# Attention and feed-forward block on eight cores: V projection ahead of the first score tile, bias projection at tick 21, GpSimd waiting during the first norm, and another list of transfers

## The diff under test

It moves work and takes some away; what is computed stays the same.

- TensorE: the four V blocks, in ticks 6 to 9 before, stand ahead of tile 0 (two, in place of two fillers) and in ticks 0 and 1. The bias projection goes from tick 10 to tick 21. The fillers of four chunks in ticks 1 and 10 are dropped. The fillers at the start are 12 (8 before), those during the norm 3 (6 before), and a short one follows each half of the transposes.
- GpSimd: after a few memsets it waits until the first norm is done; then come the biases of q and k, the split of the band line, and all eight fills of the bias table (two of them were ScalarE's), between the other setup work. The sum of x and the bias projection stands after the third pair's shift, the FFN weights after the fifth's.
- ScalarE scales the weights of q, which GpSimd did, and fills no table.
- Transfers: each load of the band table is one transfer of long rows (three before), the query constants one (two before), without a wait for a memset; the weights of the output projection and of the FFN are loaded later.

```diff
-WARM_START, WARM_NORM, WARM_STACKS, WARM_FIRST_TILE, WARM_FFN = 8, 6, 2, 2, 13
+WARM_START, WARM_NORM, WARM_STACKS, WARM_FFN = 12, 3, 2, 13
-SELECT_TICK, V_TICK, PROJ_BIAS_TICK = 2, 6, 10
+SELECT_TICK, EARLY_V, V_COPY_TICK, PROJ_BIAS_TICK = 2, 2, 9, 21
-V_TICKS = range(V_TICK, V_TICK + NB)
+V_TICKS = range(0, NB - EARLY_V)
...
             def load_band(first, end):
-                for part in range(PARTS):
-                    sp.dma_start(band_tab[CHUNK * part:CHUNK * (part + 1), first:end, :], bass.AP(
-                        band_line_dram.tensor, (part * HEADS + first) * BAND_LINE,
-                        [[1, CHUNK], [BAND_LINE, end - first], [1, BAND]])).then_inc(band_loaded[int(first > 0)], 16)
+                count = (end - first) * BAND_LINE - CHUNK
+                sp.dma_start(band_tab[:, first * BAND_LINE:first * BAND_LINE + count], bass.AP(
+                    band_line_dram.tensor, first * BAND_LINE, [[HEADS * BAND_LINE, PARTS], [1, CHUNK], [1, count]])
+                             ).then_inc(band_loaded[int(first > 0)], 16)
...
-            sp.wait_ge(q_zeroed, 1)
-            for a in range(2):
-                sp.dma_start(q_stack[CONST_ROW:EXP_ROWS, a::2, :].bitcast(U16), bass.AP(
-                    qconst.tensor, a * LEN, [[2 * LEN, 2 * CONSTS], [0, PAIRS], [1, LEN]])).then_inc(q_const_loaded, 16)
+            sp.dma_start(q_stack[CONST_ROW:EXP_ROWS, :, :].bitcast(U16), bass.AP(
+                qconst.tensor, 0, [[2 * LEN, 2 * CONSTS], [0, PAIRS], [1, 2 * LEN]])).then_inc(q_const_loaded, 16)
...
             load_band(GH, HEADS)
-            sp.dma_start(wo_packed[:, :, :], wo_rows).then_inc(wo_loaded, 16)
-            sp.dma_start(w_sb[:, FR:FV + 1, :], weights[:, FR:FV + 1, :]).then_inc(ffn_loaded, 16)
...
                 load_shift(p)
+                if p == FIRST_LOADED:
+                    sp.dma_start(w_sb[:, FR:FV + 1, :], weights[:, FR:FV + 1, :]).then_inc(ffn_loaded, 16)
+                elif p == FIRST_LOADED + 1:
+                    sp.dma_start(wo_packed[:, :, :], wo_rows).then_inc(wo_loaded, 16)
...
+            def project_v(blk):
+                mm = pe.matmul(ps_out[:, blk * DIM:(blk + 1) * DIM], xn_t[:, blk * P:(blk + 1) * P],
+                               w_sb[:, WV, :], start=True, stop=True)
+                if blk == NB - 1:
+                    mm.then_inc(v_projected, 1)
...
                 if blk % HALF_NB == HALF_NB - 1:
                     mm.then_inc(xn_transposed, 1)
+                    keep_warm(ps_max[0][:, 0:HALF], 1)
...
-            keep_warm(spare_bank, WARM_FIRST_TILE)
+            pe.wait_ge(wv_loaded, 32)
+            for blk in range(EARLY_V):
+                project_v(blk)
             for t in range(TICKS):
...
-                if 1 <= t < FIRST_EXPS[0] and t not in SELECT_TICKS and t not in V_TICKS:
-                    keep_warm_chunks(spare_bank)
                 if t in V_TICKS:
-                    blk = t - V_TICK
-                    pe.wait_ge(wv_loaded, 32)
-                    mm = pe.matmul(ps_out[:, blk * DIM:(blk + 1) * DIM], xn_t[:, blk * P:(blk + 1) * P],
-                                   w_sb[:, WV, :], start=True, stop=True)
-                    if blk == NB - 1:
-                        mm.then_inc(v_projected, 1)
+                    project_v(EARLY_V + t)
                 if t == PROJ_BIAS_TICK:
                     pe.wait_ge(bias_ready, 1)
+                    pe.wait_ge(shift_placed, 4)
...
             nc.scalar.activation(near_bias[:, :], ps_exp[0][:, 1, 0:HEADS], ACT.Copy).then_inc(near_copied, 1)
+            act.wait_ge(wqk_loaded, 16)
+            nc.scalar.activation(w_sb[:, WQ, :], w_sb[:, WQ, :], ACT.Copy, scale=float(HD) ** -0.5).then_inc(wq_scaled, 1)
             nc.scalar.activation(band_f[:, :], line_ps, ACT.Copy).then_inc(band_copied, 1)
-            act.wait_ge(near_copied, 1)
-            for p in range(ACT_FILLS):
-                tab, near = near_columns(p)
-                nc.scalar.activation(tab, near, ACT.Copy).then_inc(tab_filled, 1)
```

## What the kernel has to compute

```python
# x (8, 512, 128); 16 heads of 8; all float32
h = layernorm(x)
q, k, v = (heads(h @ w + b) for w, b in ((wq, bq), (wk, bk), (wv, bv)))
scores = q @ k.T / sqrt(8) + rel_bias[bucket(key - query)]     # 32 buckets
x = x + merge(softmax(scores) @ v) @ wo + bo

h = layernorm(x)
h_prev = h shifted by one position along the sequence, zero first
r = sigmoid((mu_r * h + (1 - mu_r) * h_prev) @ W_r.T)
kk = relu((mu_k * h + (1 - mu_k) * h_prev) @ W_k.T) ** 2
y = x + r * (kk @ W_v.T)
```

## The kernel as it stood

| | before |
|---|---|
| median of 3 runs (lowest to highest) | 93.8 us (93.72 to 95.03) |
| the profiled execution: time, span of its slowest core | 93.17 us, 91.4 us |
| spans of the eight cores | 89.8 to 91.4 us |
| TensorE busy | 83.2 us (91%) |
| VectorE busy | 69.7 us (76%) |
| ScalarE busy | 59.1 us (65%) |
| GpSimd busy | 28.6 us (31%) |
| granted TensorE clock in all 40 slices | 0.9 or more |

### Profiler output for the unedited kernel

One profiled execution on the slowest core, in us unless ns is written; L12 is line 12 of the kernel. 1 busy time (PEld: TensorE's weight loads), 2 busy tenths in 40 slices (PEclk: granted clock), 3 DMA queues, 4 the chain that ended last, 5 costly groups with the idle time before them and its releaser, 6 DMA issues.

```text
span 91.4 us, 3015 instructions; the slowest of 8 cores (89.8 to 91.4 us)
## 1 busy us (share of the span) xinstructions
PE 83.2 (91%) x1224; PEld 47.9 (52%) x1224; DVE 69.7 (76%) x212; ACT 59.1 (65%) x92; POOL 28.6 (31%) x60
## 2 busy tenths in 40 slices
PE   5989899999999899999998999998999999999900
PEld 2233644445635334487534676444684798647800
DVE  4488098998599998989999989999656309884640
ACT  0476492466859998479895598976769940098500
POOL 7998968991071010045013110105100500000000
PEclk9999999999999999999999999999999999999999
DMA  2950855883699879540351460100100000000011
GB/s 52 188 116 10 79 153 121 56 171 78 51 157 318 164 166 227 91 81 22 89 46 27 91 45 8 25 11 5 25 11 0 7 0 0 0 0 0 7 57 61
DMA packets 8957, 6.44 MB, mean 70 GB/s; under 512 B 2829, under 2 KB 8846, under 8 KB 8942
## 3 DMA queue, kind: packets, MB, share of 16 engines
q1 hardware_dynamic: 8606, 6.03, 36.0%
q10 hardware_dynamic: 336, 0.20, 0.7%
HBM read 4.60 MB, written 1.48 MB: 67 GB/s over the span
## 4 chain that ended last, share of the span: by engine, by line
PE 58%; DVE 26%; DMA 4%; ACT 3%; issue 3%; POOL 0%; DVEq 0%; SPq 0%
DVE ps_max L1043 16%; PE ps_max L582 11%; PE ps_out L670 9%; PE ps_exp L635 8%; DMA rb_sb<-rel_bias 4%; PE ps_exp L642 3%; PE ps_max L543 3%; PE ps_exp L559 3%; ACT probs L849 2%; PE ps_max L809 2%; DVE maxes L1043 2%; PE ps_misc L670 2%; PE ps_out L762 2%; PE ps_max L679 2%; PE ps_exp L553 2%
## 5 line engine op out<-in xcount | busy, mean ns | idle before, releaser
L1043 DVE CUSTOM_DVE_ANT_0 ps_max<-ps_max,bias_tab 128x512 f32<-128x512 f32 x64 | 42.8, 712 | 3.3 <-PE ps_max L582 2.2
L849 ACT ACTIVATE probs<-ps_exp 128x1024 f32<-128x1024 f32 x32 | 32.5, 1024 | 9.5 <-PE ps_exp L642 9.2
L582 PE MATMUL ps_max<-k_stack,q_stack 96*32 96x512 bf16 x256 | 27.4, 384 | 1.3 <-DVE maxes L1043 1.0
L635 PE MATMUL ps_exp<-q_stack,k_stack 116*32 116x512 bf16 x256 | 26.7, 381 | 0.3 <-ACT probs L849 0.3
L642 PE MATMUL ps_exp<-band_tab,bc_bits 96*32 96x128 bf16 (+4 forms) x256 | 19.5, 240 | 0.0
L670 PE MATMUL ps_out<-probs,v_sb 128*32 128x256 f32 (+1 forms) x200 | 18.5, 404 | 0.0
L582 PEld LDWEIGHTS ps_max<-k_stack,q_stack 96*32 96x32 bf16 x256 | 7.7, 93 | 13.8 <-DVE maxes L1043 8.8
L642 PEld LDWEIGHTS ps_exp<-band_tab,bc_bits 96*32 96x32 bf16 x256 | 9.5, 97 | 3.4
L635 PEld LDWEIGHTS ps_exp<-q_stack,k_stack 116*32 116x32 bf16 x256 | 9.3, 95 | 3.5 <-ACT probs L849 1.3
L1244 POOL CAST shift_parts<-maxes 128x8 bf16<-128x8 f32 x8 | 1.5, 189 | 26.7 <-issue 16.1
L1043 DVE DVE_READ_ACCUMULATOR2_ANT maxes<- 128x1 f32 x64 | 9.0, 141 | 0.0
(11 more groups left out here) (143 smaller groups left out, 114.3 us busy)
## 6 DMA issues: line engine op xcount, KB each, us to landing
bias_tab<-bias_line_dram SPq DMA_DIRECT2D x8, 128.0 KB, 5.2
k_stack<-k_image SPq DMA_DIRECT2D x6, 96.0 KB, 3.2
q_stack<-q_image SPq DMA_DIRECT2D x12, 48.0 KB, 2.0
band_tab<-band_line_dram SPq DMA_DIRECT2D x3, 180.0 KB, 5.0
q_stack<-qconst SPq DMA_DIRECT2D x2, 144.0 KB
w_sb<-weights SPq DMA_DIRECT2D x2, 128.0 KB, 3.3
y<-y_sb SPq DMA_DIRECT2D x2, 128.0 KB, 2.2
k_image<-parts SPq DMA_DIRECT2D x1, 192.0 KB, 5.0
```

Of the source, the lines that this page charges most:

```text
L582: mm = pe.matmul(ps_max[n % 2][c * CHUNK:(c + 1) * CHUNK, :], q_stack[0:MAX_ROWS, 2 * p + a, first:first + CHUNK], k_stack[0:MAX_ROWS, p, ...
L635: pe.matmul(ps_exp[e % 2][c * CHUNK:(c + 1) * CHUNK, a, :], k_stack[0:EXP_ROWS, p, first:first + CHUNK], q_stack[0:EXP_ROWS, 2 * p + a, :] ...
L849: nc.scalar.activation(probs[g % 2][:, p % 2, :, kb, :], ps_exp[e % 2][:, :, :], ACT.Exp).then_inc(exped, 1)
L1043: nc.vector.tensor_tensor_reduce(ps_max[n % 2][:, :], ps_max[n % 2][:, :], window, 1.0, -3.0e38, ALU.add, ALU.max, maxes[p % 2][:, a, qb:q ...
```

## A guess before measuring

The prediction took TensorE's program order to bound the kernel where the change acts. It summed -0.5 us for the head, -0.1 for the ticks and some 0.1 more for smaller waits to 93.1 us, range 91.8 to 94.1 us.

## Measured

The kernel now needs 7.7% more time.

The change made the kernel slower: 101.78 us (median of 4 runs, 100.62 to 102.2) against 93.94 us for the kernel before (4 runs, 93.72 to 95.03). The ratio is 1.077, with a 95% interval of 1.063 to 1.091.

What follows compares the result with a forecast made beforehand.

Steps and rivals of the forecast that it cites:

- the first one: Where the change acts, TensorE's program order sets the end; the chain of waits stays on TensorE almost unbroken, 4.8 to 25 us.
- The V weights landing late: Ahead of tile 0: bias line stored and read back over 1 us later, V weights late, no early clock; 94.5 us.
- The head: Before the transposes: fillers, not the norm, release them; an earlier upper clock, with the norm ready, gains 0.5 us on average.
- The ticks: Tiles of scores: moved V blocks cost time, ticks 6 to 10 gain, the bias projection returns; net about -0.1 us.
- Two V blocks in ticks 0 and 1: At the first tiles of scores: the two V blocks moved there add about 0.6 us.
- The freed ticks 6 to 10: Ticks 6 to 10 lose four V blocks, chunk fillers and the bias projection; tile 11 comes about 0.95 us sooner.
- come back in full at tick 21: At tick 21: the bias projection's 0.83 us returns, in a stretch where TensorE is busy 11.93 of 12 us.

## Looking back

### Why the prediction was wrong

It said 93.1 us, in a range of 91.8 to 94.1 us, by a sum of TensorE's work. The kernel took 101.78 us. The step that failed is the first one, that TensorE's program order sets the end where the change acts. It rested on the chain of waits up to 25 us; from 38.34 to 44.92 us a transfer set the end.

**The main cause was left out of the sum.** The band table (the relative bias that TensorE adds to the transposed scores) was put at nothing in the sum, without a reason, though each of its two loads went from three transfers to one. That one edit, made alone in the kernel before, took it from 93.14 to 101.78 us, and undoing it alone in the changed kernel took that from 101.78 to 95.82 us. The second load of the table, 606 KB issued at 26.73 us, ran on three DMA engines, the last of which had landed at 43.85 us; from 36 to 40 us just 18% of the 16 engines' time was in use. The shares of later transfers that fell to the same three engines had to wait: the bias table took 12.9 us to land, its last three landings each some 0.9 us behind one of the band table's, and the rows of maxima for the third pair of heads, 4 KB, took 6.54 us. The scores of that pair, and TensorE with them, waited for these rows until 44.92 us, 4.6 us of it idle, and the granted clock was 0.50, the level of 1.2 GHz, from 44 to 50 us. Together that put the kernel 7.4 us further behind between tiles 30 and 34. With the same long rows in three transfers, one for each part of 32 partitions, these landed in 4.6 us (median), and the kernel took 95.47 us.

The Trainium skill explains the three engines, on its page "DMA: Bandwidth & Descriptors", in "Why a DMA increments its semaphore by 16 and not by 1": the number of DMA engines is the largest number up to 16 that divides the size of the outermost dimension (leaving out those of size 1) of both access patterns. With 3 parts on the one side and 96 partitions on the other that is 3, and with 32 rows on both sides 16. The trace agrees: 0.18 x 16 = 2.9 engines busy and three landings of the one transfer, against 48 landings of the three transfers cut by parts.

**The V weights landing late: named as the other side, priced too low.** The prediction's strongest way to a loss was that the bias line (made on chip, stored and read back), behind twelve fillers, delays the transfers after it, with a time of 94.5 us. The copy of the line began at 6.92 us (6.14 before), the row behind the V weights was issued at 9.72 us (8.93 before) and landed at 15.04 us, when TensorE had been idle for 1.66 us. More than the delay, it was the V blocks' earlier place that made this a wait: by the records of their semaphore, the same weights landed at 13.69 us in the kernel before, where the first V block stood at 20.08 us. The price counted on no clock coming early, but not on the clock falling: it read 0.65 from 16 to 18 us and 0.50 from 18 to 20 us, and tile 2 came 2.78 us late. In the kernel with the band table's short rows, whose V wait is still there, a core that waited 0.9 us kept its clock and took 89.9 us, and one that waited 2.4 us read 0.50 and took 94.6 us. With the band table's short rows put back, issuing these weights ahead of the bias line's store took the kernel from 95.82 to 92.17 us. Adding up the medians: -1.0 us for the rest of the change, +3.65 us for the V weights, +6.0 us for the band table make the 8.6 us between 93.14 and 101.78 us (the runs beside the changed kernel itself show 7.8 us, from 93.94 us). These shares depend on the order: put into the kernel before, the band table's edit costs the whole 8.6 us by itself. Its last landing came at much the same time there, 43.16 us against 43.85 us, and TensorE, which was ready sooner, waited 7.4 us instead of 4.6 us.

**The head: right in mechanism, too small.** It was said that fillers, not the norm, release the transposes, that the upper clock would come sooner and the norm be ready for it, worth 0.5 us on average. The last fillers ran 0.28 us apart (0.46 us before), the transposes started 1.16 us sooner, and the norm was done 1.19 us sooner. No run parts the fillers from GpSimd's rest, so how much each of them gave stays open.

**The ticks (one tile of scores each): right in kind, the gain put too high.** Two V blocks in ticks 0 and 1 were said to cost 0.6 us: where the weights were early, the lead shrank by 0.73 us from tile 0 to tile 2. The freed ticks 6 to 10 were said to give about 1.85 us (0.9 behind to 0.95 ahead); from tile 6 to tile 11 it was 1.53 us in the changed kernel and 1.23 us with early weights. The bias projection was said to come back in full at tick 21, 0.83 us; at tile 22 the kernel fell back by 0.82 us in both. The sum of these steps, -0.7 us, is near the -1.0 us measured with both transfers put right, and that is in part luck: the head gave 0.66 us more than was counted, the ticks less.

### What to carry to other kernels

A transfer is judged by how its outermost dimension divides among the DMA engines, before its count of descriptors or issues: three transfers over 32 partitions were 6.0 us better here than one over 3 x 32, as the one ran on three of the 16 engines. When a matmul is moved forward, look up when its operands land (here 5.32 us after its issue, 1.66 us after TensorE was ready), and move their issue forward with it. An idle wait of TensorE costs its length and then, where the clock falls with it, more than that: 1.5 us more of it made a core 4.7 us slower.

### What the runs showed of the hardware that was not expected

- One slow transfer held back others that had nothing to do with it. Between 36 and 40 us four fifths of the DMA engines' time was free, and still a transfer of 4 KB, issued at 38.34 us, 11.6 us after the slow one, took 6.54 us. Only the shares on the slow transfer's three engines were late: of the bias table's sixteen landings thirteen came by 35.44 us, the last at 44.71 us.
- The granted clock did not fall at a fixed point of a wait. After 1.66 us of idle time that ended at 15.09 us it read 1.00 from 14 to 16 us, 0.65 from 16 to 18 us and 0.50 from 18 to 20 us: it fell when TensorE was busy again. In the longer waits it fell inside them: in the kernel before with the band table's long rows alone it read 0.60 from 40 to 44 us, with TensorE idle from 38.00 to 45.39 us. The Trainium skill's page "TensorE: Matmul & The Clock Gate" ("What's actually happening") names two states of the clock, 2.4 GHz when busy and 1.2 GHz after idleness; the rows agree, with 0.50 beside both idle stretches of the changed kernel's slowest core.
- Waits of the same length cost the cores of one execution different amounts. With the band table's short rows, three cores waited 1.8 us for the V weights; the one that kept its clock took 91.2 us, the two that read 0.50 took 92.4 and 92.9 us.
